# Attention row 12's probabilities transposed by TensorE instead of by DMA, with ScalarE taking the result out of PSUM

## The diff under test

For row 12 of the late stage alone the DMA transpose is left out. TensorE multiplies 13 blocks of 128 x 128 of P1[12] with the identity instead, in four turns a head (blocks 0 to 3, 4 to 7, 8 to 11, 12) into the upper half of SB, BK[3], in steps (10, 0), (10, 1), (11, 0) and (11, 1) of the next head, in which the scores don't reach that bank. ScalarE copies the bank to PT1 after each turn, ahead of the exponentials of its step. A turn waits for the copy of the turn before. The scores of (12, 1) wait for the fourth copy, the exponentials of (12, 0) for the last turn. The waits of the values on row 12, and those of the later weight loads that reuse its space, go from the DMA's semaphore to the new ones. The whole diff:

```diff
--- before.py
+++ after.py
@@ -176,6 +176,18 @@
             AHEAD, (_s - NS0 + 1) * MIXED // (NSTEP - NS0))
     else:
         UNITS[_s] = UNITS[_s - 1] + 6
+
+
+BY_PE = 12
+TURNS = [range(b, min(b + 4, BY_PE + 1)) for b in range(0, BY_PE + 1, 4)]
+TURN_AT = 4
+
+
+def turn_of(s):
+
+
+    h, f = divmod(s - NS0 - 16 - TURN_AT, 16)
+    return (h, f) if 0 <= h < NH and f < len(TURNS) else None
 
 
 NTH = sum(u % 4 == 1 for u in range(UNITS[END1 - 1] // 16))
@@ -435,6 +447,8 @@
                 return SP4[i // 2][:, (i % 2) * 512:(i % 2) * 512 + 512]
             return SP4[(2, 0, 1, 2)[i - 4]]
 
+        turn_bank = BK[3]
+
         def value_bank(g):
             return BK[6 + g % 2] if g < NG0 else BK[4]
 
@@ -443,6 +457,7 @@
 
         pP, pS, pO, pQ, pV, pW, pU, pC, pD = (
             sem(n) for n in ("pP", "pS", "pO", "pQ", "pV", "pW", "pU", "pC", "pD"))
+        pX, aX = sem("pX"), sem("aX")
 
 
 
@@ -603,9 +618,11 @@
 
                 h, j = group_at(g)
                 for i in range(4 * j, 4 * j + 4):
-                    q.wait_ge(gN, 4 * g + i % 4 + 1)
                     if g >= NG0 + 2 and i % 4 == 0:
                         q.wait_ge(pQ, g - NG0 - 1)
+                    if i == BY_PE:
+                        continue
+                    q.wait_ge(gN, 4 * g + i % 4 + 1)
                     if g >= NG0 + 2 and i % 4 == 2:
                         q.wait_ge(pO, g - 1)
                     q.dma_start_transpose(
@@ -901,7 +918,8 @@
                     for i in range(4):
                         g.wait_ge(dT1[i], 16 * NH)
                 elif n < 5:
-                    for i in range(4, 8):
+                    g.wait_ge(pX, len(TURNS) * NH)
+                    for i in range(5, 8):
                         g.wait_ge(dT1[i], 16 * NH)
                 elif n < 6:
                     g.wait_ge(pO, NG - 1)
@@ -1036,6 +1054,8 @@
                 SC = score_bank(s)
                 k0, k1 = chunk_keys(i, c)
                 late = s >= NS0
+                if late and h > 0 and (i, c) == (BY_PE, 1):
+                    t.wait_ge(aX, len(TURNS) * h)
                 if late and i == 8 and c == 0:
                     t.wait_ge(dH1[h % 2], 48 * (h // 2 + 1))
                 if late and s < NS0 + 2:
@@ -1085,7 +1105,10 @@
                 h, j = group_at(g)
                 r, end = 2 * pair, 4 * j + 2 * pair + 1
                 if kb == 0:
-                    t.wait_ge(dT1[4 * (j - 2) + r], 16 * (h + 1))
+                    if 4 * j + r == BY_PE:
+                        t.wait_ge(aX, len(TURNS) * (h + 1))
+                    else:
+                        t.wait_ge(dT1[4 * (j - 2) + r], 16 * (h + 1))
                     t.wait_ge(dT1[4 * (j - 2) + r + 1], 16 * (h + 1))
                     if pair == 0:
                         if g == NG0:
@@ -1100,6 +1123,22 @@
                              stop=pair == 1 and kb == end)
                 if kb == end:
                     m.then_inc(pO if pair else pQ, 1)
+
+            def turn_row(h, f):
+
+
+                g = NG0 + 2 * h + 1
+                if f == 0:
+                    t.wait_ge(gN, 4 * g + 1)
+                    t.wait_ge(aE, NS0 + 16 * h + 16)
+                n = len(TURNS) * h + f
+                if n > 0:
+                    t.wait_ge(aX, n)
+                for kb in TURNS[f]:
+                    m = t.matmul(turn_bank[:, kb % 4 * 128:kb % 4 * 128 + 128],
+                                 P1[BY_PE][:, kb * 128:(kb + 1) * 128], idb[:, :],
+                                 start=kb == TURNS[f][0], stop=kb == TURNS[f][-1])
+                m.then_inc(pX, 1)
 
             def head_values(g):
 
@@ -1328,6 +1367,8 @@
             for s in range(NS0, END1):
                 if s < NSTEP:
                     scores(s)
+                if turn_of(s):
+                    turn_row(*turn_of(s))
                 for g, (pair, kb) in AV1.get(s, ()):
                     pair_values(g, pair, kb)
                 for n in range(UNITS[s - 1], UNITS[s]):
@@ -1393,7 +1434,9 @@
                 if c == 0 and st < NS0 and i % 4 == 0 and h >= NPG[i // 4]:
                     n = NPG[i // 4]
                     s.wait_ge(dT0[i // 4, h % n], 16 * (h // n))
-                if c == 0 and st >= NS0 and h >= 1:
+                if c == 0 and st >= NS0 and h >= 1 and i == BY_PE:
+                    s.wait_ge(pX, len(TURNS) * h)
+                elif c == 0 and st >= NS0 and h >= 1:
                     s.wait_ge(dT1[i - 8], 16 * h)
                 if st >= NS0 and h == 0 and i == 12 and c == 0:
                     s.wait_ge(dYb[0], 64)
@@ -1408,6 +1451,14 @@
                     s.wait_ge(vF, 5 * (g - NG0) + 2)
                     s.activation(fac[:, g % 4, :, :], fac[:, g % 4, :, :], AF.Exp
                                  ).then_inc(aF, 1)
+
+            def turned(h, f):
+
+                n = len(TURNS) * h + f
+                s.wait_ge(pX, n + 1)
+                kb, m = TURNS[f][0], len(TURNS[f])
+                s.copy(PT1[1][:, kb:kb + m, 0:128], turn_bank[:, 0:128 * m]
+                       ).then_inc(aX, 1)
 
             def take_sums(g):
 
@@ -1510,6 +1561,8 @@
                         take_sums(g)
                     if OUT1[g] == st:
                         put_values(g)
+                if turn_of(st):
+                    turned(*turn_of(st))
                 if st < NSTEP:
                     exponentials(st)
                 for u in units_ended(st):
```

## The program it belongs to

```python
c_kv, x_dq = x @ W_dkv, x @ W_dq                   # 2048 -> 128
k_rope = _apply_rope(x @ W_kr, cos, sin)           # 64, shared by the heads
q_nope = jnp.einsum('bsk,hkc->bhsc', x_dq, W_qc)
q_rope = _apply_rope(jnp.einsum('bsk,hkr->bhsr', x_dq, W_qr), cos, sin)
k_nope = jnp.einsum('bsk,hkc->bhsc', c_kv, W_uk)
v = jnp.einsum('bsk,hkd->bhsd', c_kv, W_uv)
score = q_nope . k_nope + q_rope . k_rope          # per head, 2048 x 2048
attn = softmax(where(causal, score, -inf) / sqrt(128))
x = layernorm(x + (attn @ v) @ W_o)
gate = silu((x @ (wq_gate - 128).T) * s_gate)      # 2048 -> 5632
up = (x @ (wq_up - 128).T) * s_up
x = layernorm(x + ((gate * up) @ (wq_down - 128).T) * s_down)
```

## Where the time went without the edit

| what | value |
|---|---|
| time, median of 3 (lowest, highest) | 2511.48 us (2506.96, 2603.72) |
| profiled execution: its own time | 2508.3 us |
| its span on the slowest core (all cores) | 2506.8 us (2477.6 to 2506.8) |
| mean granted TensorE clock, core 7 | 0.979 |
| TensorE busy (share of span) | 2354.1 us (94%) |
| VectorE, ScalarE, GpSimd busy | 1527.0, 745.5, 405.6 us |
| late stage, first scores to last values | 397.9 to 956.6 us |
| transposes of P into PT0, PT1 | 128, median 4.5 and 6.5 us from issue to landing |

### Profiler output for the unedited kernel

The page is one execution under the profiler, slowest core; times in us unless marked ns, Lnnn a source line. Parts: engine busy times, 40 slices in busy tenths (PEclk is TensorE's granted clock), DMA queues, the critical chain, the costliest instruction groups (busy, mean ns, idle before and its releaser), DMA issues.

```text
span 2506.8 us, 36785 instructions; the slowest of 8 cores (2477.6 to 2506.8 us)
## 1 busy us (share of the span) xinstructions
PE 2354.1 (94%) x11456; PEld 1103.8 (44%) x11456; DVE 1527.0 (61%) x2645; ACT 745.5 (30%) x1449; POOL 405.6 (16%) x633
## 2 busy tenths in 40 slices
PE   6867897999999999999899999999999999999998
PEld 2334443455555554444344444444444444444443
DVE  2478455888888874476563332388887777603344
ACT  3478413666666650024331000021212212100000
POOL 5676300000000001011110100011111111110000
PEclk9889998999999999999999999999999999999999
DMA  9889998999999996859997888839996555586667
GB/s 161 175 176 170 190 242 196 171 164 167 164 162 169 161 156 169 238 87 160 158 182 155 139 178 183 168 56 168 160 155 89 87 87 89 101 148 147 143 163 198
DMA packets 461198, 390.52 MB, mean 156 GB/s; under 512 B 334416, under 2 KB 354896, under 8 KB 457936
## 3 DMA queue, kind: packets, MB, share of 16 engines
q0 software_dynamic: 64080, 167.34, 43.2%
q1 hardware_dynamic: 396928, 220.82, 39.8%
HBM read 393.39 MB, written 73.40 MB: 186 GB/s over the span
## 4 chain that ended last, share of the span: by engine, by line
PE 70%; DMA 12%; DVE 5%; issue 5%; ACT 3%; SPq 2%; POOL 2%; DVEq 0%; ACTq 0%; POOLq 0%
PE SA L1229 7%; PE SC L1229 7%; PE SD L1168 6%; PE SD L1229 6%; PE SD L1284 6%; PE SA L1284 6%; PE SB L1284 5%; PE SC L1284 5%; PE SB L1229 5%; PE SC L1168 3%; PE SC L1097 3%; DMA rl<-z_d 3%; DMA y_d<-xn 3%; PE SA L1051 2%; DMA PTo<-PGo 2%
## 5 line engine op out<-in xcount | busy, mean ns | idle before, releaser
L1630 DVE TENSOR_REDUCE nmx<-SA 128x1 f32<-128x1024 f32 (+1 forms) x176 | 182.1, 1039 | 53.8 <-PE SA L1051 38.0
L1403 ACT ACTIVATE P<-SA,nmx 128x1024 bf16<-128x1024 f32 x128 | 142.6, 1114 | 160.0 <-DVE nmx L1630 159.8
L1630 DVE TENSOR_REDUCE nmx<-SB 128x1 f32<-128x384 f32 (+7 forms) x176 | 132.8, 760 | 18.9 <-PE SB L1057 17.9
L1568 ACT COPY zt<-SA 128x512 f32<-128x512 f32 x8 | 4.7, 586 | 467.4 <-PE SA L1284 461.7
L1701 DVE TENSOR_SCALAR dw<-dw 128x2048 bf16<-128x2048 bf16 x40 | 27.7, 694 | 185.9 <-DMA dw<-wd 185.7
L1168 PE MATMUL SD<-yT,gw 128*128 128x512 f16 x512 | 131.5, 382 | 9.0 <-DMA yT<-y1b 9.0
L955 POOL DMA_DIRECT2D a_0a<-wg x128 | 67.7, 530 | 387.1 <-PE SA L1229 226.6
L1168 PE MATMUL SD<-yT,uw 128*128 128x512 f16 x512 | 129.9, 379 | 0.0
L1229 PE MATMUL SA<-yT,a_0a 128*128 128x512 f16 x512 | 122.6, 383 | 0.6 <-DVE zt L1763 0.6
L1701 DVE TENSOR_SCALAR dwf<-dwf 128x2048 bf16<-128x2048 bf16 x43 | 29.5, 692 | 152.4 <-DMA dwf<-wd 152.3
L1229 PE MATMUL SC<-yT,a_1a 128*128 128x512 f16 x512 | 120.9, 379 | 0.3 <-DVE zt L1763 0.3
(11 more groups left out here) (282 smaller groups left out, 4748.3 us busy)
## 6 DMA issues: line engine op xcount, KB each, us to landing
a_0a<-wg POOLq DMA_DIRECT2D x128, 256.0 KB, 5.2
a_1a<-wu POOLq DMA_DIRECT2D x128, 256.0 KB, 7.4
dwf<-wd POOLq DMA_DIRECT2D x43, 512.0 KB, 7.9
dw<-wd POOLq DMA_DIRECT2D x40, 512.0 KB, 9.7
z_d<-zy SPq DMA_DIRECT2D x72, 256.0 KB, 5.5
rl<-z_d SPq DMA_DIRECT2D x72, 256.0 KB, 9.7
zy<-y_d SPq DMA_DIRECT2D x64, 256.0 KB, 12.3
gw<-wg POOLq DMA_DIRECT2D x24, 512.0 KB, 6.7
```

The lines of the kernel that those rows point to most:

```text
L1403: s.activation(probs(h, i)[:, k0:k1], score_bank(st)[:, 0:k1 - k0], AF.Exp, bias=nmx[:, g % 4, c, i % 4:i % 4 + 1], accum_out=lsum[:, g % ...
L1568: s.copy(zt[tt % 4][:, :], BK[tt]).then_inc(aD, 1)
L1630: v.tensor_reduce(nmx[:, g % 4, c, i % 4:i % 4 + 1], score_bank(st)[:, 0:k1 - k0], AX.X, ALU.max, negate=True).then_inc(vM, 1)
```

## Timing with the edit

New time over old: 1.0105, so slower.

The changed kernel took 2537.36 us (2524.6 to 2539.4) against 2509.22 us before, with a ratio of 1.0105, 95% interval 1.0061 to 1.0148. The ratio compares the fast executions alone, that is, without one of the kernel before that took 2603.72 us. Timed again later (last experiment) it gave 1.0062, interval 1.0019 to 1.0105. It is slower by about one per cent, inside the 2%. The profiled execution took 2536.1 us; its cores span 2500.2 to 2534.5 us.

What follows compares the result with a forecast made beforehand. TensorE, busy 96.8 to 97.7% from 500 to 900 us, was taken to bound the stage. Terms 16 + 6 + 2 = 24 us, less 1 us for the last head, gave 2534 us, range 2514 to 2554.

Steps and rivals of the forecast that it cites:

- the transposes taken from the DMA would give nothing back: Late stage, 397 to 957 us: the 16 DMA transposes that go away free nothing that holds the end back.
- the way forecast to the other side: Relieved DMA engines speed up all cores' weight loads and stores, 19.5 us of exponential waits go: about 2505 us; faster by over 2%: 0.03.
- The term for the 208 matmuls: Late stage, TensorE: 208 more matmuls of 128 columns, 13 a head, cost 12 to 23 us, taken as 16.
- The upper end of the span, 0.11 us: Price per added matmul, from four value matmuls with changing weights that take 0.60 us, the last 0.27.
- The term for the wait of the second turn: Step (10,0): TensorE waits for ScalarE's new copy before its second turn, some 0.4 us a head new, 6 us in all.
- the forecast's 2 us for this: Late stage: exponentials pushed back by up to 0.6 us may hold a later score step, 2 us added.

## Afterwards

### Why the prediction was near the measured time and off in its parts

**The main cause.** The kernel is slower because TensorE, the engine that bounds the stage of the late rows (97% busy), was given turns (up to four matmuls with the identity, which transpose as many blocks of row 12) and one wait a head. The stage, from the first to the last value matmul on the tile PT1, took 487.9 us before and 504.7 us with the change, 16.8 us more. With the turns alone, without ScalarE's copies and the waits for them, it took 493.8 us: 5.9 us came with the matmuls. The other 10.9 us came with the copies, and nearly all of it in one place: the second turn, which must wait for ScalarE to copy out the first. It stands in step (10,1), that of query row 10 with its keys beyond the first 1024. That step took 2.90 us, against 2.19 without the copies and 2.20 before, as the mean of 13 heads. 0.7 us in the 15 heads that have this turn makes some 10 us.

**That the transposes taken from the DMA would give nothing back** was right. With row 12's transposes left out in 15 of 16 heads and nothing in their place, the stage took 488.1 us in the median. The DMA engines were 95 to 101% busy there before, which looks like a limit, but on seven of eight cores TensorE waited 0.5 us at most for transposes. On the eighth it waited 5.0 us for three of them and the stage took 497.8 us; one core without the 16 transposes still took 493.2 us, with a wait of 3.7 us. Whether the change makes such hold-ups rarer isn't shown. So the way forecast to the other side, a relieved DMA that speeds everything up, did not open.

**The term for the 208 matmuls, taken at 16 us from a span of 12 to 23, was too large.** The pitch, from one start to the next, was 0.057 us, the low end, which makes 11.9 us if all of it lies bare. But only 5.9 us showed without the copies. The first and third turns cost 0.23 us each, the four matmuls at their pitch. The rest fell into gaps of two kinds. In step (10,1) the values waited, in every other head, for ScalarE's copy of finished values from PSUM to the tile cat, and there the second turn cost nothing; in the others it cost 0.11 us. And where TensorE waited for exponentials, it waited less after the turns: in one step (11,0) 0.22 us and not 0.56, and in step (11,1), with the one matmul of the fourth turn, waits of 0.30 to 0.33 us in three heads went, so that this step became 0.06 us shorter on average. The upper end of the span, 0.11 us, came from value matmuls of 256 columns, twice as many as one of a turn has. The step that failed is the multiplication of a count by a price, 0.077 us each and so above the pitch, without asking which of the matmuls fall into a gap. The Trainium skill, "VectorE: DVE Perf Modes", section "The three transpose paths", gives 390 ns for one 128x128 bf16 transpose on TensorE. The trace is lower: one matmul with the identity took 0.22 us by itself, and four back to back took 0.39 us together.

**The term for the wait of the second turn was the right mechanism.** Forecast: 0.4 us a head, 6 us in all, as a wait of 0.6 us less the 0.17 us of the wait for cat that it replaces. The wait itself came out as forecast, 8.4 us in 15 pieces, 0.56 each. But 10.9 us came with the copies. In the head around 727 us ScalarE's copy for the turn started 0.48 us after the one to cat (727.48 after 727.00), and the values started 0.35 us after the turn did (728.57 after 728.22). So the values go on 0.83 us later than in the same head before, where they had waited for the copy to cat alone, and the turn no longer lies inside that gap. The step took 3.12 us against 2.28. In the heads without a wait for cat it grew by 0.83 us or a little more, unless it had held another wait. The mean over 13 heads is 0.70 us, as in three of them a wait for exponentials of 0.35 to 0.56 us that the step had held before went. With a single block in each turn and the copies at full size, step (10,1) took 2.90 us all the same: the wait was as long, and the values started 0.33 us after the one matmul.

Whether this term was too small depends on where the second turn's matmuls are counted. The forecast's 0.4 us and its price for four matmuls, 0.31, make 0.71 us for the step, which is what it grew by. Counted as the runs separate them, the turn is free there without the wait, and the whole 0.71 us between 2.19 and 2.90 came with the wait.

The Trainium skill, "PSUM — Partial Sum Buffer", section "Engine vs sequencer instructions", says that ScalarE's queue is strictly first in, first out, and that matmuls start and end in program order. The trace agrees with both: the first turn was finished at 726.05, its copy began at 727.48 behind the tanh and the copy to cat, and TensorE's next values began only behind the turn that waited.

**No cost of exponentials pushed back shows.** With the second to fourth turns moved one step on, ScalarE did all the same copies, ahead of the exponentials of their steps, and the stage took 498.0 us. Its 10.1 us above before are less than the 11.9 us of bare matmuls. In the changed kernel TensorE's waits for exponentials even fell, from 9.0 to 6.7 us between 485 and 955 us on the slowest core. So the forecast's 2 us for this, which had no row behind them, had nothing to match. The 6.7 us between the two kernels is the price of where the second to fourth turns stand, as nothing else in the work differs: step (10,1) gives back 0.71 us a head, and two later steps, which take the moved matmuls, cost 0.23 and 0.07 us more.

**The sum.** Forecast 2534 us, 23 us more than before; the stage gives 16.8 us. The first comparison, 2537.36 us and 1.0105, held about 9 us more than the stage. They don't lie in the stage, and the profiles show another source of such differences in both kernels. The first token sets behind the stage, from their first product to the first of the down projection, took 244.2 us on the least disturbed core before and 244.3 after, and up to 264.8 us before and 266.1 us after. What the cores hit have in common is that ScalarE waits for a DMA load of the tile rl from the buffer z_d, and TensorE then for ScalarE. From 1080 to 1400 us core 0 of the changed kernel, one of them, shows the first two of these waits, and core 5, the least disturbed, the third:

```profile
ACT y1s L1582 <- DMA rl<-z_d: 26.3, 5, 9.3
...
PE SD L1268 <- ACT zt L1512: 15.5, 5, 7.1
```

```profile
ACT y1s L1582 <- DMA rl<-z_d: 1.3, 1, 1.3
```

The slowest core of the kernel before had the same two waits with 26.7 and 13.9 us. A loss of clock follows: behind its wait of 7.1 us TensorE of core 0 had a granted clock of 0.51, the level of 1.2 GHz, from 1280 to 1285 us, and 1.00, that of 2.4 GHz, in the 5 us after. The window (its length, the engines' busy times, clock, DMA share, GB/s):

```profile
1280.00:1285.00 5.00, 4.35 (x11) 1.63 (x12) 4.01 (x7) 0.51 (x2) 0.00 (x0) 0.51 0.25 79
```

Which core is hit changes between executions: cores 0 and 1 in this profile, cores 2 and 3 in the later one of the same kernel. Its slowest core moved by 15 us in four executions, nearly as much as the change costs. Why the load comes late there stays open. The second comparison, 1.0062, is the stage's 16.8 us within its interval; both intervals hold 1.0067. That the 9 us are chance is likely but not shown, since the first interval also holds more. So it is luck that the forecast came within 4 us of the time. For the stage it was 6 us too high, and its terms missed in opposite directions: by the runs' own separation the matmul term was 10 us too large and the wait term, with its 2 us for exponentials, 3 us too small.

### What to carry to other kernels

A matmul added to a bound engine is not priced by its pitch alone: look at whether the step that it goes to has a wait in it. Here it was free inside an old gap and dear behind a new wait. Where two engines pass one PSUM bank to and fro, try the second use a step behind the other engine's copy; here one step was worth 6.7 us without any work less. And a busy share of the DMA engines near 100% doesn't show that they are the limit. Look for waits of the bounding engine that end with a DMA, and on every core: here seven of eight had 0.5 us at most in this stage before, and the eighth had 5.0 us, with a stage 9.9 us longer.

### What the runs showed that was not expected

A single step's length, averaged over the heads, repeats from core to core within 0.02 us where no DMA held the core up, and the stage within 0.3 us on most cores, while the total of the same kernel moves by 15 us between executions (2524.6 to 2539.4). A cause of 6 us could be shown in the stage where the totals could not tell it from nothing: turns without copies gave a ratio of 0.9995 (0.9965 to 1.0025) and yet a stage of 493.8 to 494.0 us on every core, 5.9 us above the median before.

What stays open is the spread of the kernel with one block a turn, whose stage spread over 4 us from core to core (499.7 to 503.8). On one core 2.3 us of that was a wait for a DMA transpose, with the DMA less loaded than before; why it came there stays open.
